# A macaron block with two routed expert stages: early scatters waited for one block later, second weights loaded one block earlier, and TensorE's expert indices loaded four tiles at a time

**Trace summary.** One profiled execution on the slowest core, in us unless ns is written; L12 is line 12 of the kernel. 1 busy time (PEld: TensorE's weight loads), 2 busy tenths in 40 slices (PEclk: granted clock), 3 DMA queues, 4 the chain that ended last, 5 costly groups with the idle time before them and its releaser, 6 DMA issues. The chain is left out here.

```text
span 1972.4 us, 38968 instructions
## 1 busy us (share of the span) xinstructions
PE 1429.6 (72%) x9504; PEld 1114.3 (56%) x9505; DVE 1338.9 (68%) x3681; ACT 831.3 (42%) x2114; POOL 782.3 (40%) x951
## 2 busy tenths in 40 slices
PE   3979999998797830299999907797840199999900
PEld 3968333335695620299999903355630199999900
DVE  5854677775585871288888868975880288888867
ACT  1134666664123621266666602123630266666600
POOL 0000443443000776444444465400776444444443
PEclk9989899999798975599999957998985599999955
DMA  3028344440002534644444352201533644444356
GB/s 119 1 86 266 116 97 94 95 94 7 0 1 60 162 128 143 212 128 123 126 125 123 107 199 86 86 0 57 160 129 132 223 126 124 123 127 125 107 203 233
DMA packets 170787, 229.47 MB, mean 116 GB/s; under 512 B 66294, under 2 KB 123990, under 8 KB 170070
## 3 DMA queue, kind: packets, MB, share of 16 engines
q1 hardware_dynamic: 139142, 149.90, 27.4%
q0 software_dynamic: 26112, 73.44, 10.2%
q10 hardware_dynamic: 5456, 5.25, 0.8%
HBM read 134.10 MB, written 103.28 MB: 120 GB/s over the span
## 5 line engine op out<-in xcount | busy, mean ns | idle before, releaser
L835 POOL DMA_INDIRECT x_slots<-moe_early_rows,moe_slot_i x192 | 200.2, 1043 | 293.4 <-DVE moe_slot_i L986 236.1
L1284 PE MATMUL moe_routed_ps_x<-ident,moe_late_rows 128*128 128x128 f32 x576 | 112.6, 277 | 242.6 <-DMA moe_late_rows<-x_slots 220.4
L1197 POOL DMA_INDIRECT y_rows<-moe_late_rows,work x192 | 186.0, 969 | 257.6 <-DVE moe_late_rows L1262 250.5
L606 DVE TENSOR_SCALAR at_w<-at_s 128x1024 f32<-128x1024 f32 x144 | 174.9, 1222 | 66.0 <-PE at_s L625 65.4
L1294 PE MATMUL moe_routed_ps_h<-moe_w_hi,moe_routed_xT_hi 128*128 x576 | 212.3, 369 | 0.3
L1284 PEld LDWEIGHTS moe_routed_ps_x<-ident,moe_late_rows 128*128 128x128 f32 x576 | 69.8, 141 | 248.1 <-DMA moe_late_rows<-x_slots 221.4
L576 ACT ACTIVATE at_w<-at_s,threshold 128x1024 f32<-128x1024 f32 x144 | 160.7, 1117 | 88.1 <-PE at_s L625 88.1
L1315 PE MATMUL moe_routed_ps_y<-moe_w_hi,moe_routed_hT_hi 112*128 x576 | 186.6, 324 | 1.2 <-DVE moe_routed_hT_hi L1255 1.2
L1294 PE MATMUL moe_routed_ps_h<-moe_w_lo,moe_routed_xT_hi 128*128 x576 | 187.3, 325 | 0.0
L1294 PE MATMUL moe_routed_ps_h<-moe_w_hi,moe_routed_xT_lo 128*128 x576 | 187.0, 325 | 0.0
L1242 DVE TENSOR_TENSOR moe_routed_xT_lo<-moe_routed_ps_x,moe_routed_xT_hi 128x256 fp32r<-128x256 f32 x288 | 122.0, 424 | 93.3 <-ACT moe_routed_xT_hi L1211 85.2
(11 more groups left out here) (235 smaller groups left out, 3688.6 us busy)
## 6 DMA issues: line engine op xcount, KB each, us to landing
moe_late_rows<-x_slots SPq DMA_DIRECT2D x288, 128.0 KB, 2.3
parts<-pr_parts SPq DMA_DIRECT2D x16, 1024.0 KB, 6.1
sm_sm_combine_rows<-y_rows SPq DMA_DIRECT2D x32, 512.0 KB, 5.2
combine_rows<-y_rows SPq DMA_DIRECT2D x32, 512.0 KB, 6.5
moe_w_lo<-in_w SPq DMA_DIRECT2D x64, 176.0 KB, 2.6
Q<-parts SPq DMA_DIRECT2D x96, 64.0 KB, 2.5
K<-parts SPq DMA_DIRECT2D x96, 64.0 KB, 3.3
at_Q<-parts SPq DMA_DIRECT2D x96, 64.0 KB, 2.5
```

The costliest lines, as they stand in the source:

```text
L606: evacuate(dve, it, k, 1, lambda out, s: nc.vector.tensor_scalar(out, s, -THRESHOLD, 0.0, ALU.add, ALU.max))
L835: self.nc.gpsimd.indirect_dma_start(out=self.x_slots[:, :], out_offset=bass.IndirectOffsetOnAxis(ap=self.slot_i[:, g, j, k:k + 1], axis=0) ...
L1197: nc.gpsimd.indirect_dma_start(out=y_dram[:, :], out_offset=bass.IndirectOffsetOnAxis(ap=dest[i % DESTS], axis=0), in_=y[i % Y_WAYS], in_o ...
L1284: last = nc.tensor.transpose(ps_x[p % 2][:, k * P:(k + 1) * P], rows[p % ROWS_AHEAD][:, k * P:(k + 1) * P], ident)
```

**Starting point.**

| | before |
|---|---|
| median of three runs | 1974.21 us |
| profiled execution | 1974.22 us, span 1972.4 us |
| TensorE (PE) matmul busy | 1429.6 us (72%) |
| VectorE (DVE) busy | 1338.9 us (68%) |
| ScalarE (ACT) busy | 831.3 us (42%) |
| GpSimd (POOL) busy | 782.3 us (40%) |
| mean granted TensorE clock | 0.874 |

**Task.**

```python
logits = jnp.einsum('ed,btd->bte', gate_w, x)
scores = jax.nn.sigmoid(logits) + gate_b
weights, indices = jax.lax.top_k(scores, TOP_K)            # 4 of 16 experts
weights = weights / weights.sum(-1, keepdims=True)
shared_out = jax.nn.silu(x @ w1_shared) * (x @ w3_shared) @ w2_shared
...
h3 = jax.nn.silu(h1 * h2)                                   # h1 = x w1[e], h2 = x w3[e], 176 wide
experts_out = jnp.einsum('btec,ecd->bted', h3, w2_routed)
routed_out = jnp.einsum('bted,bte->btd', experts_out, router_probs)
return shared_out + routed_out
```

**Modification.** Early and late scatters count on semaphores of their own. The wait for the early ones moves from GpSimd at the end of the shared block to ScalarE at the start of the second block. The raw second weights are loaded into a buffer of their own by the shared block. The twelve small VectorE operations that make the tile tables move from the end of the shared block to the second block, before VectorE's low parts. `iota16` is stored once and broadcast. TensorE loads eight expert values ahead of every fourth tile in place of sixteen ahead of every twelfth.

```diff
-    def wait_sent(self, pool, groups):
+    def wait_early_sent(self, eng):
         for j in range(GT):
-            pool.wait_ge(self.scattered[j], 16 * TOP_K * groups)
+            eng.wait_ge(self.early_sent[j], 16 * TOP_K * (GROUPS - LATE_GROUPS))
+
+    def wait_late_sent(self, eng):
+        for j in range(GT):
+            eng.wait_ge(self.late_sent[j], 16 * TOP_K * LATE_GROUPS)
...
 # shared block
                     sp.dma_start(w13[1][:, k, e, :].bitcast(F32), ...).then_inc(raw_loaded[n % len(raw_loaded)], 16)
+                of = inp["w2"].rearrange("p (e n) -> p e n", e=EXPERTS)
+                for rows, k, rows_of in ((slice(0, P), 0, slice(0, P)), (slice(0, HB), 1, slice(HA, HID)), (slice(HB, P), 1, slice(HA, HID))):
+                    sp.dma_start(w2_lo[rows, k, :, :].bitcast(F32), of[rows_of, :, :]).then_inc(second_loaded, 16)
+                sp.wait_ge(second_loaded, 16 * 3)
...
                 dispatch.send(pool, range(GROUPS - LATE_GROUPS))
-                dispatch.wait_sent(pool, GROUPS - LATE_GROUPS)
...
-                end = Chain(dve, sem(name + "_end_links"), 64)
-                (the twelve operations on the tables)
...
 # second block
             def _(act):
-            for n in range(pairs):
-                act.wait_ge(loaded[n], 16 * 3)
-                for e in (2 * n, 2 * n + 1):
+                dispatch.wait_early_sent(act)
+                for e in range(EXPERTS):
                     nc.scalar.copy(w2[0][:, :, e, :], w2[1][:, :, e, :].bitcast(F32)).then_inc(hi_ready, 1)
...
             def _(dve):
+                end = Chain(dve, sem(name + "_end_links"), 64)
+                (the twelve operations on the tables)
+                for e in range(EXPERTS):
+                    dve.wait_ge(hi_ready, e + 1)
+                    low = w2[1][:, :, e, :]
+                    nc.vector.tensor_tensor(low, low.bitcast(F32), w2[0][:, :, e, :].bitcast(F32), ALU.subtract)
...
 # third block, TensorE
-                    if p == 0:
-                        from_tile = max(i - 4, 0) if isinstance(i, int) else i - 4
-                        number = min(i + long_turn, count) - from_tile if isinstance(i, int) else long_turn + 4
+                    if p % GT == 0:
+                        from_tile = max(i - GT, 0) if isinstance(i, int) else i - GT
+                        number = min(i + GT, count) - from_tile if isinstance(i, int) else 2 * GT
                         values = experts_of(mybir.EngineType.PE, from_tile, number)
```

More of the change, by code:

```diff
@@ L822, in __init__ @@
         self.slots_ready = sem(name + "_slots_ready")
-        self.scattered = [sem(f"{name}_scattered{n}") for n in range(GT)]
+        self.early_sent, self.late_sent = ([sem(f"{name}_{n}_sent{j}") for j in range(GT)] for n in ("early", "late"))
     def rows(self, g):
@@ L838, in send, with shared_and_dispatch @@
                         in_=self.rows(g)[:, j, :], in_offset=None
-                        ).then_inc(self.scattered[j], 16)
-    def wait_sent(self, pool, groups):
+                        ).then_inc((self.early_sent if g < GROUPS - LATE_GROUPS else self.late_sent)[j], 16)
+    def wait_early_sent(self, eng):
         for j in range(GT):
-            pool.wait_ge(self.scattered[j], 16 * TOP_K * groups)
-def shared_and_dispatch(nc, sem, name, X, norm, ident, inp, ws13, ws2, w13, tables, shares, dispatch, slot_tables):
-    gate_b, iota16, pair4, later, iota_slot, expert_base = tables
-    tile_expert, tile_row, pad_start = slot_tables
+            eng.wait_ge(self.early_sent[j], 16 * TOP_K * (GROUPS - LATE_GROUPS))
+    def wait_late_sent(self, eng):
+        for j in range(GT):
+            eng.wait_ge(self.late_sent[j], 16 * TOP_K * LATE_GROUPS)
+def shared_and_dispatch(nc, sem, name, X, norm, ident, inp, ws13, ws2, w13, w2_lo, tables, base, shares, dispatch):
+    gate_b, iota16, pair4, later, expert_base = tables
     cols = 2 * HID + EXPERTS
@@ L867, in shared_and_dispatch @@
         total, inv, dest = sb("total", [P, GT]), sb("inv", [P, GT]), sb("dest", [P, GT, EXPERTS])
-        base, slot, slotf = sb("base", [P, EXPERTS]), sb("slot", [P, GT, EXPERTS]), sb("slotf", [P, TOP_K, GT])
+        slot, slotf = sb("slot", [P, GT, EXPERTS]), sb("slotf", [P, TOP_K, GT])
         hot_slot = sb("hot_slot", [P, TOP_K, GT, EXPERTS])
         ones, later16 = sb("ones", [P, P], BF16), sb("later16", [P, P], BF16)
-        counts_i = sb("counts_i", [P, EXPERTS], I32)
-        n_tiles, ends, delta, unit = (sb(n, [P, EXPERTS]) for n in ("n_tiles", "ends", "delta", "unit"))
-        reached, found = sb("reached", [P, SLOT_TILES, EXPERTS]), sb("found", [P, 2, SLOT_TILES])
         ps_x, ps_h, ps_t, ps_y = ps("x"), ps("h"), ps("t"), ps("y")
@@ L876, in shared_and_dispatch @@
                  "h_turned", "hT_ready", "y_made", "y_ready", "links", "logits_ready",
-                 "scores_ready", "mask_ready", "ranked", "w13_hi_ready", "w13_lo_ready")
+                 "scores_ready", "mask_ready", "ranked", "w13_hi_ready", "w13_lo_ready", "second_loaded")
         (rows_ready, x_turned, xT_ready, h_made, first_ready, prod_ready,
          h_turned, hT_ready, y_made, y_ready, links, logits_ready,
-         scores_ready, mask_ready, ranked, w13_hi_ready, w13_lo_ready) = (sem(f"{name}_{n}") for n in names)
+         scores_ready, mask_ready, ranked, w13_hi_ready, w13_lo_ready, second_loaded) = (sem(f"{name}_{n}") for n in names)
         raw_loaded = [sem(f"{name}_raw_loaded{n}") for n in range(4)]
@@ L958, in choose @@
                     vec.tensor_scalar(total[:, :], total[:, :], 2.0, None, ALU.mult)
-                    chain.link(vec.tensor_tensor(onehot[:, :, :, :], iota16,
+                    chain.link(vec.tensor_tensor(onehot[:, :, :, :], iota16.unsqueeze(1).unsqueeze(1).to_broadcast([P, TOP_K, GT, EXPERTS]),
                                                  idxf[:, :, :].unsqueeze(3).to_broadcast([P, TOP_K, GT, EXPERTS]), ALU.is_equal))
@@ L989, in _ @@
                 vec.memset(ones[:, :], 1.0)
-                vec.memset(unit[:, :], 1.0)
                 vec.tensor_copy(later16[:, :], later)
@@ L1098, in _ @@
                         last.then_inc(y_made, 1)
[L1101 to L1109, removed]
-            for n in range(pairs):
[L1111 to L1125, removed]
-                act.wait_ge(loaded[n], 16 * 3)
-                for e in (2 * n, 2 * n + 1):
-                    nc.scalar.copy(w2[0][:, :, e, :], w2[1][:, :, e, :].bitcast(F32)).then_inc(hi_ready, 1)
[L1130 to L1140, removed]
@@ new lines, in split_second_and_pad, with sb, _ @@
+def split_second_and_pad(nc, sem, name, inp, w2, dispatch, base, tables, slot_tables):
+    iota_slot, expert_base = tables
+    tile_expert, tile_row, pad_start = slot_tables
+    vec = nc.vector
+    hi_ready, padded, tables_ready = sem(name + "_hi_ready"), sem(name + "_padded"), sem(name + "_tables_ready")
+    with ExitStack() as mem:
+        def sb(n, shape, dt=F32):
+            return mem.enter_context(nc.sbuf_tensor(f"{name}_{n}", shape, dt))
+        counts_i = sb("counts_i", [P, EXPERTS], I32)
+        n_tiles, ends, delta, unit = (sb(n, [P, EXPERTS]) for n in ("n_tiles", "ends", "delta", "unit"))
+        reached, found = sb("reached", [P, SLOT_TILES, EXPERTS]), sb("found", [P, 2, SLOT_TILES])
+        with nc.Block() as block:
+            @block.sync
+            def _(sp):
+                sp.dma_start(dispatch.x_slots[EXPERTS * CAP:, :], inp["spare_rows"]).then_inc(padded, 16)
+                sp.wait_ge(tables_ready, 1)
+                _, starts = nc.values_load_multi_w_load_instructions(
+                    pad_start[0:1, 0:EXPERTS], engines=[mybir.EngineType.SP], min_val=0, max_val=EXPERTS * CAP - P,
+                    skip_runtime_bounds_check_because="a count of at most TOKENS beyond the start of an expert's CAP rows")
+                for n, start in enumerate(starts):
+                    sp.dma_start(dispatch.x_slots[bass.ds(start, P), :],
+                                 inp["pad_rows"][n * P:(n + 1) * P, :]).then_inc(padded, 16)
+                sp.wait_ge(padded, 16 * (EXPERTS + 1))
+            @block.scalar
+            def _(act):
+                dispatch.wait_early_sent(act)
+                for e in range(EXPERTS):
+                    nc.scalar.copy(w2[0][:, :, e, :], w2[1][:, :, e, :].bitcast(F32)).then_inc(hi_ready, 1)
+            @block.vector
+            def _(dve):
+                end = Chain(dve, sem(name + "_end_links"), 64)
+                end.item(0)
+                vec.memset(unit[:, :], 1.0)
+                end.link(vec.tensor_tensor(n_tiles[:, :], base[:, :], expert_base, ALU.subtract))
+                vec.tensor_copy(pad_start, base[:, :]).then_inc(tables_ready, 1)
+                end.link(vec.tensor_scalar(counts_i[:, :], n_tiles[:, :], float(P - 1), None, ALU.add))
+                end.link(vec.tensor_scalar(counts_i[:, :], counts_i[:, :], 7, None, ALU.arith_shift_right))
```

(43 more changed lines are left out.)

**Predicted.** It took GpSimd's scatters (the late ones bounding the second block) and TensorE's reloads in the third block as what matters. 1974.2 us less 6 for the landing wait, with loads near zero, gave 1968 us, range 1955 to 1978 us.

**After the run.** New time over old: 1.0061, so slower.

The changed kernel takes 1985.2 us (median of four runs, 1983.0 to 1989.5) against 1974.07 us for the kernel before (four runs, 1972.3 to 1974.4). The ratio is 1.0061 with a 95% interval of 1.0041 to 1.0081: it is slower by 11 us. The profiled execution took 1983.01 us, the fastest of the four.

The account below looks back on a forecast made before the run.

Parts of the forecast that it names:

- landing wait: End of the shared block: taking the last early scatters' landing off GpSimd saves 2.4 to 4 us a layer, about 6 us in all.
- TensorE's loads: Third block: three loads of eight values replace one of sixteen per twelve tiles; between 8 us saved and 4 lost, near zero.
- the one on hiding: Third block: queued matmuls hide 0.25 to 0.63 us of a reload, so eight values show only 0.26 to 0.45 us.
- the 1.15 us: Third block: cost of reloading sixteen values, from 3.16 us for a tile with the reload against 2.01 us without.
- a gain of 8 us: Third block, linear load: eight values show 0.26 us, three times 0.78 in place of 1.15 us, in about 22 reloads.
- a loss of 4 us: Third block, if sixteen values take only 1.4 us: 0.25 us hidden, eight show 0.45 us, three times 1.35 us.
- the other 8 us of the step: Between early and late scatters: rest of GpSimd's 10.57 us idle time, barrier and block start, about 8 us, expected to stay.
- Second weights and tables: Shared and second blocks: claimed to be off the path of GpSimd's scatters in both versions; no size given.
- The rival that was named for a slower kernel: Third block: large fixed part, 1.15 us at each load, about 2019 us; slower by over 0.2% had chance 0.14 overall.

**Why the prediction was wrong.**

The prediction said 1968 us, with a gain of 6 us from the scatters' landing wait and nothing either way from TensorE's loads. The kernel took 1985.2 us.

**The main cause** is TensorE's loading of 24 expert values in twelve tiles in place of 16. In loads of eight and of sixteen every value costs TensorE about 0.07 us: eight values in mid-loop cost 0.51 to 0.56 us, four cost 0.18 to 0.23 us, and sixteen with the loop's turn cost 1.25 us. A round of twelve tiles grows from 25.3 to 25.84 us, and the third block of each layer from 300.9 to 308.1 us, 14 us in both. With sixteen values every twelfth tile put back, the changed kernel took 1971.9 us, the time of the kernel before (ratio 0.9996, 0.9985 to 1.0006). With the loads alone changed, the kernel before took 1989.7 us (ratio 1.0092, 1.0074 to 1.011). With three loads kept but of 8, 4 and 4 values, so that only the four values behind the first are loaded again, as in the kernel before, the changed kernel took 1970.2 us.

**The step that failed** is the one on hiding. The prediction held that TensorE works on queued matmuls while its values are loaded, that this hides 0.25 to 0.63 us of each load, and that a load of half the size would therefore show much less than half: 0.26 to 0.45 us. It measured 0.51 and 0.56 us in mid-loop, and 0.74 us at the head of the loop with the loop's turn: half the values cost half as much, so no fixed part of a load was hidden. (Loads of four, at 0.18 to 0.23 us, leave room for under 0.1 us hidden in each, an estimate from 0.07 us a value.) The hidden part had been found by setting a duration of another engine (SyncE's 1.78 us for sixteen values, from one DMA issue to the next) against the 1.15 us that TensorE stood longer. That the difference lies between the engines and not in hiding is the simplest reading; no run measured it. Had the 1.15 us been divided by sixteen values and multiplied by 24, it would have given 1.7 us a round, 0.6 us more than before, 13 us in 22 rounds, close to the 14 us measured. The prediction said that half as many values again are loaded, but used it only to choose near zero between a gain of 8 us and a loss of 4 us.

The 1.15 us was itself short. The tile behind the load is 0.1 us late as well, so the load with its loop turn costs 1.25 us. Where the loop is entered from straight code, at the twelfth tile, the same load costs 1.10 us in the kernel before (tiles at 848.68, 851.69 and 853.79 us), so the turn of the loop seems to be 0.15 us. In the changed kernel eight values cost 0.58 us there (tiles at 847.19, 849.70 and 851.78 us) against 0.74 us in the loop, 0.16 us less. One of the twelve such entries in the six traces doesn't fit: the changed kernel with sixteen values took 1.26 us at it in the first layer, and 1.08 us in the second. That is worked out, and no run took the loop away.

The Trainium skill ("TensorE: Matmul & The Clock Gate", the table at its head) gives TensorE's queue a depth of 64. A tile has 15 matmuls and 15 weight loads, so by that figure two tiles' instructions, some 4 us of work, could wait in it (an estimate), and a short load would cost nothing. The measurement decides: four values, the smallest load tried, cost 0.18 to 0.23 us, and the third block grew by 7.1 us. Why the queue doesn't cover the load, and how full it was, was not tested.

**The landing wait** was forecast rightly as being on the path, but mis-sized. The prediction took 2.4 to 4 us a layer; the step from early to late scatters shrank by 1.74 us, from 11.53 to 9.79 us, in each layer. In the kernel before with this wait alone moved from GpSimd to SyncE, the gain came through to the end: 1969.8 us, ratio 0.9986 (0.9975 to 0.9998). That the other 8 us of the step are the barrier and the block's start, and stay, was right (GpSimd's idle time is still 8.83 us).

**Second weights and tables.** The prediction also held that the second weights and the tables are off the path of the scatters. The traces speak against it: they touch it through VectorE. GpSimd's scatters run one after another, 1.27 us each, and set the length of both blocks; one that starts while a large two-input VectorE operation runs takes up to 2.74 us. In the kernel before, the early scatters met the two operations on the tables:

```profile
719.05 2.56 DVE L1034 TENSOR_TENSOR moe_shared_reached<-moe_iota_slot,moe_shared_ends 128x2304 f32<-128x2304 f32 x1
719.89 2.57 POOL L835 DMA_INDIRECT x_slots<-moe_early_rows,moe_slot_i  x1 [0.30 <-issue]
...
724.08 2.56 DVE L1037 TENSOR_TENSOR moe_shared_reached<-moe_shared_reached,moe_shared_delta 128x2304 f32<-128x2304 f32 x1
725.31 2.17 POOL L835 DMA_INDIRECT x_slots<-moe_early_rows,moe_slot_i  x1 [0.30 <-issue]
```

The move of the tables takes this from the early scatters (128.2 us from first to last before, 125.4 us after) and gives it to the late ones, which also meet the low parts of the second weights, now done back to back. The late scatters went from 41.5 to 45.1 us from first to last; some 3.0 us of the 3.6 us are the two scatters behind the tables' operations (2.74 and 2.17 us). With the wait's 1.7 us the sum is a gain of 1.0 us in the first layer and 1.3 us in the second, not 3. This reading is from the traces; no run moved the tables alone. Set against the 14 us lost in the third blocks, these 2.3 us leave about 12 us; 11 us were measured.

The Trainium skill ("SBUF — State Buffer", "Who interferes with whom") says that a VectorE instruction with two SBUF inputs contends with a GpSimd instruction that reads SBUF, and that a reduction never does. The trace agrees: a scatter that started while the two-input operation of 769.80 us ran took 2.74 us, and beside the reduction at 772.39 us one took 0.97 us. Which of the two starts first matters in the trace: the scatter at 774.77 us, 0.06 us ahead of the next two-input operation, took 0.97 us.

**The range**, 1955 to 1978 us, was too narrow because it weighed only how much is hidden between 0.25 and 0.63 us, and never nothing. With nothing hidden its own sum gives a loss of 13 us in the loads and about 1981 us. The rival that was named for a slower kernel, a large fixed part in each load with 2019 us, was on the right side for the wrong reason: no fixed part was seen.

**What stays open.** Between the last tile of the first layer and the first scatter of the second, the changed kernel's profile is 3.8 us shorter (246.3 against 250.1 us). Three profiles of kernels with the changed blocks give 246.3, 247.2 and 248.2 us, three with the blocks of before 250.1, 249.9 and 251.9 us. The difference sits from the start of the combining loads to the first loads of the second layer, a stretch with the same code in all six: 201.2 to 204.2 us with the changed blocks, 205.6 to 205.9 us with those of before. The combining loads in it take 118 to 121.5 us. The granted clock of the stage goes with its length: 0.83 at 246.3 and 247.2 us, 0.82 from 248.2 to 250.1 us, 0.81 at 251.9 us. Whether the difference belongs to the change wasn't tried; the kernel before by itself varied from 1968.6 to 1978.8 us in 25 runs.

**What to carry to other kernels.**

Price register loads on a busy TensorE by the number of values in a round, from the engine's own timeline, over the late tile behind the load too. Splitting a load here neither costs nor saves much; loading values again does cost: 8, 4 and 4 values in three loads cost as little as 16 in one, and 8, 8 and 8 cost 14 us more. Before work is moved between blocks on the ground that its engine has slack, look which operations of the engine at the limit it will meet there.

**What the runs showed of the hardware.**

An expert value loaded into a TensorE register costs about 0.07 us in a stream of matmuls with no other wait (0.51 to 0.56 us for eight, 1.10 us for sixteen without the loop's turn), and about 0.05 us in a load of four (0.18 to 0.23 us). A scatter by an indirect DMA from GpSimd takes 0.97 us, 1.4 to 1.5 us in a row of 128x512 two-input VectorE operations, and up to 2.74 us where it starts while a 128x2304 one runs, ending 0.83 us after it; a reduction of 128x2160 leaves it at 0.97 us.
